# A Mamba, WKV and ternary-FFN decoder block: order of the sums, a GpSimd wait, and one state's inputs by a paired diagonal

### Which function is being tuned?

```python
proj = layernorm(x) @ in_proj_w                   # 256 -> 2 * 512: hidden, gate
u = silu(causal_conv4(hidden) + conv_b)
dt_in, B, C = split(u @ x_proj_w)                 # 128, 16, 16
dt = softplus(dt_in @ dt_proj_w + dt_proj_b)
for t in range(128):                              # state: 512 channels x 16 states
    state = state * exp(dt[t] * A) + (dt[t] * u[t]) * B[t]
    y[t] = (state * C[t]).sum(over the 16 states)
x = x + ((y + u * D) * silu(gate)) @ out_proj_w
x = x + wkv(w, u_x, layernorm(x), ctx)            # decayed sums over time, per channel
x = x + layernorm(x) @ ternary(weight).T + bias
```

### Which lines change?

The sum of a unit in the steady part is issued one unit sooner (four behind the fill, not five), with the first sums spread over the fills of units 8 and 9; what is left of the sums between the tail's fills moves accordingly, and the fills of p1, l1a and l1b now stand in a row. State 5's input for batch 0 comes from a diagonal in place of ScalarE's scaled copy; VectorE builds both diagonals of state 5 in one instruction. GpSimd waits for these before its product of unit 8. The output product of batch 0's last block is issued ahead of the transpositions of batch 1.

```diff
--- before.py
+++ after.py
@@ -42,8 +42,9 @@
 SPLIT = 3
 GATE_AFTER = [12, 15]
 BY_BATCH = 4
-SUM_LAG = 5
-BOTH_BY_DIAGONAL = (8,)
+SUM_LAG = 4
+RAMP_SUMS = {8: 3, 9: 6}
+BOTH_BY_DIAGONAL = (5, 8)
 
 
 def build_decoder(nc, x, ctxT, hid_w, gate_w, x_proj_w, dt_proj_w, out_proj_w, ffn_wT, ffn_b, vectors, out):
@@ -466,7 +467,7 @@
                 if k in GATE_AFTER:
                     pe.wait_ge(b_ok, 1)
                     gate_chunk(1, GATE_AFTER.index(k))
-                while k > RING_FROM + 4 and summed <= k - SUM_LAG:
+                while k >= RING_FROM + 4 and summed < RAMP_SUMS.get(k, k - SUM_LAG + 1):
                     add_up(summed)
                     summed += 1
 
@@ -492,13 +493,12 @@
             pe.wait_ge(ld["w_out"], 16)
             p0, l0, p1, l1a, l1b = range(TAIL_FROM, UNITS)
             fill(p0)
-            for k in range(summed, TAIL_FROM - 3):
+            for k in range(summed, TAIL_FROM - 2):
                 add_up(k)
             fill(l0)
-            add_up(TAIL_FROM - 3)
             add_up(TAIL_FROM - 2)
+            add_up(TAIL_FROM - 1)
             fill(p1)
-            add_up(TAIL_FROM - 1)
             fill(l1a)
             fill(l1b)
             add_up_tail(p0)
@@ -512,9 +512,9 @@
             add_up_tail(l1a)
             add_up_tail(l1b)
             out_product(2, 0)
+            out_product(3, 0)
             z_transpose(2)
             z_transpose(3)
-            out_product(3, 0)
             for m in range(MT):
                 out_product(m, 1)
 
@@ -1065,6 +1065,8 @@
                     if n0 in ns:
                         pool.wait_ge(ld_c[i], 16)
                 pool.wait_ge(scan_ok, k + 1)
+                if k == RING_FROM + 4:
+                    pool.wait_ge(diag_dve, 1)
                 if k < TAIL_FROM:
                     s = unit_states(k).rearrange("p (m t) -> p m t", t=TOK)
                     cs = c_rep[:, ns[0]:ns[0] + 1, :].broadcast_to((P, len(ns), TOK))
```

### Where does the old version spend its time?

How to read it: one execution, slowest core, us unless ns; L and a number is a source line. 1 busy time by engine, 2 the same in 40 slices (tenths; PEclk the granted TensorE clock), 3 DMA queues, 4 the chain that set the end, 5 groups by cost and what they waited for, 6 DMA issues and landing times.

```text
span 88.8 us, 1410 instructions; the slowest of 8 cores (87.5 to 88.8 us)
## 1 busy us (share of the span) xinstructions
PE 81.4 (92%) x482; PEld 69.1 (78%) x482; DVE 66.4 (75%) x108; ACT 64.4 (72%) x142; POOL 56.3 (63%) x53
## 2 busy tenths in 40 slices
PE   5979799979999999999999999999998999589970
PEld 5949545637469999998899979999996877389730
DVE  4386895867939689999969994969697634699860
ACT  2386977698999999999999999419950713655150
POOL 6317889209992887999996889497969000041630
PEclk9999988887578888888888888888888888888888
DMA  1969994100049920000000000000000000000003
GB/s 13 226 168 289 338 280 80 16 0 7 27 145 257 359 112 0 0 0 0 7 4 0 0 0 0 0 7 0 0 0 0 0 0 0 0 0 7 0 0 118
DMA packets 2631, 5.47 MB, mean 62 GB/s; under 512 B 432, under 2 KB 1344, under 8 KB 2496
## 3 DMA queue, kind: packets, MB, share of 16 engines
q1 hardware_dynamic: 2336, 4.98, 19.1%
q10 hardware_dynamic: 288, 0.39, 2.2%
HBM read 5.10 MB, written 0.28 MB: 61 GB/s over the span
## 4 chain that ended last, share of the span: by engine, by line
PE 84%; DMA 6%; DVE 3%; ACT 2%; issue 1%; ACTq 0%; DVEq 0%
PE psum L341 19%; PE psum L326 17%; PE psum L330 10%; DMA w_hid<-hid_w 6%; PE psum L356 6%; PE psum L477 5%; PE psum L394 3%; PE psum L560 3%; PE psum L400 3%; PE psum L406 3%; PE psum L537 2%; PE psum L386 2%; PE psum L434 2%; PE psum L352 2%; PE psum L410 1%; PE psum L527 1%
## 5 line engine op out<-in xcount | busy, mean ns | idle before, releaser
L1073 POOL TENSOR_TENSOR state<-state,c_rep 128x1024 f32<-128x1024 f32 (+1 forms) x17 | 34.7, 2053 | 7.0 <-DVE state L878 6.8
L878 DVE TENSOR_TENSOR_SCAN state<-decay,psum 128x1024 f32<-128x1024 f32 (+1 forms) x13 | 25.2, 1952 | 5.4 <-PE psum L326 4.3
L646 ACT ACTIVATE decay<-dt,A_neg 128x254 f32<-128x254 f32 x48 | 20.4, 503 | 0.0
L326 PE MATMUL psum<-diag_b,dtuT 128*128 128x128 f32 x112 | 20.1, 309 | 0.0
L326 PEld LDWEIGHTS psum<-diag_b,dtuT 128*128 128x128 f32 x112 | 18.3, 225 | 0.9 <-issue 0.8
L341 PE MATMUL psum<-ident,state 128*128 128x128 f32 x120 | 18.2, 305 | 0.0
L341 PEld LDWEIGHTS psum<-ident,state 128*128 128x128 f32 x120 | 16.2, 157 | 1.5 <-issue 1.3
L330 PE MATMUL psum<-ident,scan_in 128*128 128x128 f32 x64 | 14.7, 306 | 0.0
L590 ACT ACTIVATE scan_in<-dtuT,b_col 128x512 f32<-128x512 f32 x16 | 11.3, 720 | 3.1 <-PE psum L330 3.1
L878 DVE TENSOR_TENSOR_SCAN state<-tail_decay,psum 128x1024 f32<-128x1024 f32 (+1 forms) x5 | 9.2, 1848 | 1.7 <-PE psum L330 1.7
L330 PEld LDWEIGHTS psum<-ident,scan_in 128*128 128x128 f32 x64 | 9.4, 158 | 0.1
(11 more groups left out here) (137 smaller groups left out, 126.9 us busy)
## 6 DMA issues: line engine op xcount, KB each, us to landing
c_rep<-c_rows SPq DMA_DIRECT2D x1, 1152.0 KB, 11.2
w_gate<-gate_w SPq DMA_DIRECT2D x1, 512.0 KB, 9.3
w_out<-out_proj_w SPq DMA_DIRECT2D x1, 512.0 KB, 10.1
c_rep<-c_rows SPq DMA_DIRECT2D x1, 512.0 KB, 8.4
w_x<-x_proj_w SPq DMA_DIRECT2D x1, 320.0 KB, 6.6
w_hid<-hid_w ACTq DMA_DIRECT2D x1, 256.0 KB, 5.5
w_hid<-hid_w SPq DMA_DIRECT2D x1, 256.0 KB, 6.0
w_dt<-dt_proj_w SPq DMA_DIRECT2D x1, 256.0 KB, 7.0
```

Source lines behind the costliest of these rows:

```text
L326: last = nc.tensor.matmul(to, dtuT[:, b, cols], diag_b[:, by_diagonal.index((n, b)), :], start=True, stop=True)
L646: nc.scalar.activation(to, dt[:, m, :].rearrange("p (b t) -> p b t", b=NB)[:, :, 1:T], ACT.Exp, scale=A_neg[:, m, n:n + 1]).then_inc(decay ...
L878: nc.vector.tensor_tensor_scan(unit_states(k), by.rearrange("p c t -> p (c t)"), source, 0.0, ALU.mult, ALU.add).then_inc(scan_ok, 1)
L1073: nc.gpsimd.tensor_tensor(s, s, cs, ALU.mult).then_inc(prod_ok, 1)
```

### What were the times without the change?

| | |
|---|---|
| median of 2 runs | 90.98 us (90.67 to 91.3) |
| profiled execution: its time, its span | 90.57 us, 88.8 us |
| spans of the 8 cores | 87.5 to 88.8 us |
| mean granted TensorE clock | 0.837 (cores 0, 1, 4, 5: 0.836 or 0.837), 0.823 or 0.824 (2, 3, 6, 7) |
| TensorE busy | 81.4 us, 92% |
| VectorE, ScalarE, GpSimd busy | 66.4, 64.4, 56.3 us |
| chain that ended last | TensorE 84%, DMA 6%, VectorE 3% |

### Faster or slower?

New time over old: 1.0123, so slower.

The changed kernel takes 91.93 us (median of 11 runs, 90.6 to 92.94), the kernel before in the same comparison 90.69 us (10 runs, 90.14 to 91.3). The medians are 1.24 us apart; the ratio, 1.0123 with a 95% interval of 1.0067 to 1.0179, is taken over the fast executions alone, in which neither die lagged behind, and says 1.1 us slower. The interval excludes no change, and the loss is within 2%. The profiled execution took 92.08 us, its span is 90.3 us.

The account below looks back on a forecast made before the run. TensorE was taken to bound the kernel where the change acts; +0.9 us up to the gating's transposition (diagonals' 0.53 included) and about +0.1 for the output block gave +1.0, 92.0 us. Predicted 91.9 us, range 91.1 to 92.7.

Parts of the forecast that it names:

- TensorE bounds the kernel where the change acts: From the gate product to the weights' column sum TensorE runs without a wait; only its work or gaps count, reordering nothing.
- A tile by a diagonal costs 0.27 us, by a transposition 0.13: State 5's batch 0, four tiles: +0.53 us on TensorE; the 0.7 us taken from ScalarE is off the path.
- p1's fill comes 1.58 us later: Tail fills: scans of p1 and l1a end near 68.0 us, delaying gating and its transposition, +0.9 us including the diagonals' 0.53.
- The moved output block: Ahead of batch 1's transpositions: fills a gap of some 0.2 us but exposes ScalarE's copy, about +0.1 us.
- GpSimd's wait costs a few tenths: GpSimd's wait for the diagonals: a few tenths of a us on an engine with room.
- The way to the other side: Tail: scans catch up, the moved block closes gaps, the second layernorm starts sooner; ends near 90.6 us, no separate chance given.

### Why was the prediction right, and which terms were mis-sized?

The measured cause of the loss is threefold: one state's input tiles cost TensorE twice as much by a diagonal, one sum placed ahead of a late fill delays the scans behind it, and an output product moved ahead of a transposition lays a copy bare. From unit 4's fill to the first transposition of the second layernorm's x the changed kernel takes 51.21 us, the kernel before 50.15: 1.06 us more, which agrees with the times (ratio 1.0123, interval 1.0067 to 1.0179, that is 1.1 us). The largest part is state 5's diagonal, with GpSimd's wait for it: 0.54 us (with the output block in its old place the stretch took 50.98 us with the diagonal and 50.44 without), because each of its four tiles costs TensorE 0.27 us in place of 0.13. The place of one sum ahead of p1's fill costs 0.35 us (50.44 with it, 50.09 with this sum behind p1's fill again), the moved output block 0.23 us (51.21 against 50.98). The shorter lag by itself gives 0.06 us (50.09 against 50.15). 0.54 + 0.35 + 0.23 - 0.06 = 1.06. The parts are the steps of one chain of kernels from before to after, so their sum is no proof by itself; two of them were also measured on the kernel before alone, 0.50 us for a state by diagonals and 0.22 us for the output block.

- *TensorE bounds the kernel where the change acts, and reordering alone brings nothing there.* Right. With the sums four units behind and their first ones spread, but the last one left behind p1's fill, the stretch took 50.09 us against 50.15. TensorE had no wait there before, so an earlier sum only exchanged places with a fill.
- *A tile by a diagonal costs 0.27 us, by a transposition 0.13; four tiles add 0.53 us, and ScalarE's saving is off the path.* Right. With three states given to diagonals on the kernel before, every start from p0's fill on was 1.50 us later, 0.50 us a state, and the kernel took 92.25 us against 90.44. VectorE's idle time ahead of unit 13's scan is put down to ScalarE's decays in both profiles, and grew with ScalarE relieved, from 0.70 to 1.21 us: that scan starts 0.27 us after TensorE has gone on from unit 13's fill to the next sum, before (45.34, 45.61) and after (47.34, 47.61), so it is the fill that it waits for.
- *p1's fill comes 1.58 us later, its scan and l1a's then hold up the gating, and the transposition comes 0.9 us late.* The mechanism was right, the size a little high: the fill was 1.55 us late, the gating 0.73 us (it starts 42.37 us behind unit 4's fill, before 41.64), the transposition 0.76 us, 0.14 less than forecast. Of these 0.14 us 0.03 are the fill; most of the rest is that the gating follows l1a's scan without the small gap that the forecast left between them. With the order of the sums changed and nothing else, TensorE showed the wait of 0.49 us for l1a's scan though no work was added, and putting one sum more ahead of p1's fill in the changed kernel delayed everything behind by 1.10 us and took it to 92.90 us (90.44 for the kernel before beside it). Before the change that fill had slack: l1a's scan ended 66.41 us into the span (63.01 + 3.40) and the gating waited for sums until 67.15. With the order alone changed, p1's fill is 1.0 us later (37.18 us behind unit 4's fill, before 36.18) and l1a's fill and the tail's sums are not, so the slack of 0.75 us is used up, and the gating starts 0.17 us later than before (41.81 us behind unit 4's fill, before 41.64).
- *The moved output block fills a gap of 0.2 us and exposes a copy, about +0.1 us.* Right in direction, forecast at less than half its size, and from no row: this is the term that was mis-sized. Moved alone on the kernel before it cost 0.22 us, put back in the changed kernel it gave 0.23 us back. TensorE's gaps there sum up as follows. In its old place the block ran while ScalarE copied the gated y out of PSUM, and the gaps were all ahead of and between batch 1's transpositions, where the gating on VectorE ends at 72.32 and 72.67 us: in the kernel before from 71.69 us (block 2's two records, 0.53 us) to 72.39, and 0.64 us for four transpositions that take 0.53, so 0.17 + 0.11 = 0.28 us. In the new place, moved alone on the kernel before, both output blocks and the four transpositions run without a gap (71.57 to 72.62, to 73.15), but then TensorE waits for the copy: 73.53 - 73.15 = 0.38 us, and the eight products behind it take 2.22 us for 2.10 us of work, the other 0.12 us being in the first record behind the wait (0.38 us until the next one starts, where 0.26 is usual). ScalarE's second copy is done at 73.75 us and the products that need it start near 74.7, so it is not exposed. That is 0.50 us exposed for 0.28 us of gaps filled; the forecast had about 0.3 for 0.2.
- *GpSimd's wait costs a few tenths on an engine with room.* Right: its product of unit 8 started 0.88 us after it went idle (0.54 before) and ended near 38.3 us (two products in 4.70 us from 35.96), and TensorE took it up at 44.15.
- *The way to the other side, in which the second layernorm starts sooner and pays for the diagonals.* It did not come. The statistics of batch 0 start 5.08 us behind the gated y's transposition (74.25 - 69.17) where it had been 5.81 (73.77 - 67.96), which only makes up for that transposition's delay: behind unit 4's fill it is 48.29 us, before 48.26. And sooner statistics would have gained nothing here: TensorE takes x's transposition in program order behind all eight output products. The chain that ended last, after:

```profile
74.22 0.28 PE psum L353 x2
...
74.52 0.39 ACT z L716
...
74.95 2.39 PE psum L478 x8
77.34 0.54 PE psum L527 x4
```

The chain goes from the transposition of the gated y over ScalarE's copy into the products and from these into x's transposition; batch 0's statistics are not in it.

The forecast was +1.0 us by its sum and the traces show +1.06, partly because two errors cancel: 0.14 us too much up to the gated y's transposition (0.76 for 0.9) and 0.20 too little behind it (0.30 for 0.1, of which the output block is 0.22; the rest stands at p1's sum, which starts at 69.79 us, just behind the end of GpSimd's product near 69.7, and not at once behind the transpositions as before). The 91.9 us themselves came that close to the measured 91.93 by luck as well: they were reckoned from a kernel before of 90.98 us (two runs) that measured 90.69 in the comparison, so that +0.9 was forecast where the medians moved by 1.24 and the ratio by 1.1 us.

### What carries over to other kernels?

When an engine has no gap, its work can't be shortened by reordering, and any work moved onto it from an idler engine is paid in full (look at the core that sets the time: here only cores at the low clock had no gap): read from the trace what one tile costs there in either form before relieving the other engine. In a tail the order does count, even on a saturated engine, since each fill starts a chain on other engines: compare, for each chain, when it ends with when its result is asked for (here 0.75 us of slack), and put nothing ahead of the last fills that isn't asked for sooner. A block placed between a producer and its consumer hides a copy between the two; moving it ahead of the producer uncovers that copy.

### What else the runs showed

VectorE's product of l1b with C (128x512, both inputs in SBUF) took 0.69 us before and 1.23 us after. GpSimd was then still at its own products:

```profile
67.38 3.59 POOL L1075 TENSOR_TENSOR state<-state,c_rep 128x1024 f32<-128x1024 f32 x2 [0.79 <-DVE state L878]
```

```profile
70.28 1.23 DVE L931 TENSOR_TENSOR state<-state,c_rep 128x512 f32<-128x512 f32 x1
```

GpSimd's end at 70.97 lies 0.69 us into VectorE's instruction, which ends 0.54 us later. With the order of the sums alone the same overlap gave the same 1.23 us (GpSimd until 69.81, VectorE from 69.14), and with three states by diagonals, where GpSimd had ended at 70.45 and VectorE began at 70.62, it took 0.69 us again. Of the eight traces the four with an overlap of 0.67 to 0.69 us all show 1.23 us, the four with 0.06 us or none all show 0.69. The Trainium skill says in GPSIMD Engine Reference, section Specifications, that the SBUF interfaces of GpSimd are shared with VectorE and that the two contend when a VectorE instruction has two SBUF inputs; these traces agree. It cost nothing here: the instruction ended at 71.51 us, and TensorE came to the sums of l1a and l1b at 71.94.

TensorE's granted clock stayed at 0.81 in all three stretches between unit 4's fill and the end of the fills, before (25.50 to 34.10, 34.10 to 54.30, 54.30 to 66.90 us) and after, though the last one is almost wholly transpositions. The view of windows of the kernel before (stretch; busy us of each engine; clock, share of the DMA engines, GB/s):

```profile
34.10:54.30 20.20, 20.20 (x142) 18.77 (x141) 18.02 (x15) 20.20 (x48) 18.17 (x9) 0.81 0.00 1
54.30:66.90 12.60, 12.60 (x98) 12.60 (x97) 10.15 (x5) 8.01 (x12) 9.94 (x5) 0.81 0.01 1
```

0.81 of 2.4 GHz lies between the engine's two levels, 1.2 and 2.4 GHz; what makes it is not shown here. In these stretches neither the longer work nor the mix of diagonals and transpositions moved it, so the loss does not come from a change of clock.

Yet the loss shows almost only where the clock is low. In many executions some cores had a mean granted clock of 1.000. Over all executions whose cores are on record (the two kernels' in different comparisons), their median span is 79.7 us for the kernel before (34 cores) and 79.85 for the changed one (12 cores), 0.15 us apart, where cores at 0.832 to 0.839 are 1.05 us apart (87.5 and 88.55) and those at 0.82 1.4 us (88.6 and 90.0). The one sum ahead of p1's fill delayed the gated y's transposition by 0.25 us at 0.81 (42.65 us behind unit 4's fill with it, 42.40 without); in the cores at full clock of the same two traces it is 37.77 and 39.93 us with it, 37.79 and 39.91 without. In such a core TensorE has waits where at 0.81 it has none (0.45 us for GpSimd's product ahead of a sum of the tail), which is room for what is added to it; how much of the diagonal's cost goes into it no trace here shows. The metric is the slowest core, and that one nearly always ran at the low clock.
